# Moving x tiles and second weight halves from SyncE's DMA queue to ScalarE's

**Profile.** The page is one execution under the profiler, slowest core; times in us unless marked ns, Lnnn a source line. Parts: engine busy times, 40 slices in busy tenths (PEclk is TensorE's granted clock), DMA queues, the critical chain, the costliest instruction groups (busy, mean ns, idle before and its releaser), DMA issues.

```text
span 5293.6 us, 45857 instructions; the slowest of 8 cores (5223.2 to 5293.6 us)
## 1 busy us (share of the span) xinstructions
PE 3435.2 (65%) x14380; PEld 1295.2 (24%) x14380; DVE 1684.9 (32%) x3093; ACT 1942.3 (37%) x2677; POOL 521.5 (10%) x916
## 2 busy tenths in 40 slices
PE   1157777667788847777555555666667677677762
PEld 1022323344454512222111111111121121121210
DVE  3222121443222143343124444333333223222226
ACT  0012222222222212222234343555546556556750
POOL 1100000000000000010122111110101111001110
PEclk9978888778777867877666666777778777788875
DMA  8733333211111033333200101001110110110000
GB/s 200 192 104 122 124 112 109 79 60 40 40 41 41 17 119 135 109 134 116 78 27 29 38 31 38 18 22 45 38 36 20 36 45 16 39 40 26 33 23 23
DMA packets 219359, 343.27 MB, mean 65 GB/s; under 512 B 88755, under 2 KB 119475, under 8 KB 219126
## 3 DMA queue, kind: packets, MB, share of 16 engines
q1 hardware_dynamic: 140198, 242.80, 13.8%
q0 software_dynamic: 25552, 80.76, 4.6%
q10 hardware_dynamic: 53376, 16.78, 1.3%
HBM read 260.60 MB, written 75.50 MB: 63 GB/s over the span
## 4 chain that ended last, share of the span: by engine, by line
PE 42%; DVE 18%; ACT 17%; issue 10%; DMA 8%; POOL 3%; DVEq 1%; SPq 0%; ACTq 0%; POOLq 0%
ACT arena_b L1271 9%; PE psQ L684 9%; PE pc L724 5%; PE pc L1240 4%; ACT k_sb L1271 4%; PE psQ L1068 4%; PE psQ L1264 3%; PE pc L1058 2%; POOL arena_b L1280 2%; DVE stat L811 2%; PE psQ L1316 2%; PE psQ L1321 2%; DVE arena_b L808 1%; DVE k_sb L808 1%; DVE stat L569 1%
## 5 line engine op out<-in xcount | busy, mean ns | idle before, releaser
L1271 ACT ACTIVATE arena_b<-psQ,negC 128x1024 bf16<-128x1024 f32 x792 | 863.7, 1152 | 457.5 <-PE psQ L1264 406.0
L684 PE MATMUL psQ<-arena_b 128*128 128x512 bf16 x2048 | 585.4, 441 | 143.3 <-ACT arena_b L700 45.1
L1240 PE MATMUL pc<-arena_b,v_sb 128*65 128x512 bf16 x1584 | 552.0, 434 | 102.4 <-POOL arena_b L1280 102.1
L1264 PE MATMUL psQ<-arena_b 64*128 64x512 bf16 x1528 | 345.7, 443 | 298.6 <-ACT arena_b L1271 199.9
L1327 DVE COPY arena_f<-psQ 64x512 f32<-64x512 f32 x64 | 43.7, 682 | 1388.4 <-PE psQ L1316 1388.4
L1271 ACT ACTIVATE k_sb<-psQ,negC 128x1024 bf16<-128x1024 f32 x360 | 416.6, 1157 | 22.5 <-PE psQ L1264 22.2
L1068 PE MATMUL psQ<-arena_b,k_sb 128*128 128x256 bf16 x2176 | 334.2, 307 | 25.3 <-ACT arena_b L1073 19.6
L724 PE MATMUL pc<-arena_b 128*128 128x512 bf16 x1024 | 267.1, 430 | 100.0 <-DMA arena_b<-wvB_s 53.4
L684 PEld LDWEIGHTS psQ<-arena_b 128*128 128x128 bf16 x2048 | 205.3, 109 | 471.0 <-issue 359.9
L1280 POOL TENSOR_SCALAR_AFFINE_SELECT arena_b<-arena_b 128x512 bf16<-128x512 bf16 x352 | 207.7, 617 | 1140.1 <-ACT arena_b L1271 1135.1
L691 ACT ACTIVATE arena_b<-psQ 128x512 bf16<-128x512 f32 x256 | 152.6, 596 | 447.8 <-PE psQ L684 207.3
(11 more groups left out here) (173 smaller groups left out, 4127.6 us busy)
## 6 DMA issues: line engine op xcount, KB each, us to landing
arena_f<-x SPq DMA_DIRECT2D x64, 512.0 KB, 6.1
arena_f<-xs SPq DMA_DIRECT2D x64, 512.0 KB, 4.6
arena_b<-wkT_s SPq DMA_DIRECT2D x16, 1024.0 KB, 8.2
arena_b<-wqT_s SPq DMA_DIRECT2D x16, 1024.0 KB, 7.0
arena_b<-wvT_s SPq DMA_DIRECT2D x16, 1024.0 KB, 6.7
xs<-arena_f POOLq DMA_DIRECT2D x32, 512.0 KB, 3.4
arena_b<-wkB_s SPq DMA_DIRECT2D x16, 1024.0 KB, 7.1
arena_b<-wqB_s SPq DMA_DIRECT2D x16, 1024.0 KB, 7.5
```

The source lines that it names most:

```text
L684: p.op("tensor", lambda e_, b=bank, ws=wslot, dc=dc, ec=ec: e_.matmul(b.ap()[:, :], wbuf[:, ws, dc % 4, ec * 128:(ec + 1) * 128], lnxT[:, ...
L1240: p.op("tensor", lambda e_, hh=hh, kc=kc, h=h, att=att, pos=pos, kcnt=kcnt: e_.matmul(pb[4 + hh].ap()[0:65, :], v_sbB[:, kc, h, :], att, s ...
L1264: p.op("tensor", lambda e_, b=bank, hh=hh, ks=kslots[ksl], koff=koff, pr=pr: e_.matmul(b.ap()[:, :], ks[hh * 64:(hh + 1) * 64, koff:koff + ...
L1271: p.op("scalar", lambda e_, ap=AP2[pos % 3], half=half: e_.activation(ap[:, :, :], psQ.ap()[:, half * 1024:(half + 1) * 1024], AF.Exp, bia ...
```

**Timings so far.**

| | us |
|---|---|
| time before, median of 2 runs (5259.19 to 5308.38) | 5283.78 |
| the profiled execution | 5295.19 |
| its span, core 6, the slowest | 5293.6 |
| spans of the eight cores | 5223.2 to 5293.6 |
| TensorE matmuls busy | 3435.2 (65%) |
| ScalarE busy | 1942.3 (37%) |
| VectorE busy | 1684.9 (32%) |
| matmuls of K and Q passes (L684), 2048 | 585.4 |
| matmuls of V passes (L724), 1024 | 267.1 |

**Computes.**

```python
x = x + attn_a(layernorm(x), w_q, w_k, w_v, w_o)      # causal, one head of width 1024
x = x + ffn(layernorm(x), ...)                        # 1024 -> 64, 16 inner, -> 1024
x = x + attn_b(layernorm(x), Wq, Wk, Wv, Wo, gamma, beta)   # causal, 16 heads of 64
x = x + ffn(layernorm(x), ...)
# attn_a: q, k, v = x @ w_q.T, x @ w_k.T, x @ w_v.T; softmax(q k^T / 32, causal) v; @ w_o.T
# attn_b: the same per head, scores / 8, then heads @ Wo plus its input, a layer norm
#         with gamma and beta
# layernorm: (x - mean) / sqrt(var + 1e-5) over the last axis
# x: (8, 4096, 1024) float32
```

**Modification.** The second half of each pass's weights, and all x tiles of `phase_a`, are issued from ScalarE's instruction stream, into its DMA queue, instead of SyncE's. First halves stay on SyncE. Sizes, buffers, semaphores and the place of each call in the program stay as they are.

```diff
         def load_half(slot, mat_s, half):
-            p.wait("sync", PE, slot_pe_rel[slot])
-            dma("sync", wbuf[:, slot, :, :],
+            eng = "sync" if half == 0 else "scalar"
+            p.wait(eng, PE, slot_pe_rel[slot])
+            dma(eng, wbuf[:, slot, :, :],
                 mat_s.rearrange("c p d -> p c d")[:, half * 4:(half + 1) * 4, :],
                 wsems[slot])
             slot_uses[slot] += 1
...
         def chunk_ln_part1(tc):
             stv = stat.ap()
             for stt in range(4):
-                p.wait("sync", DVE, x_aff_rel[stt])
+                p.wait("scalar", DVE, x_aff_rel[stt])
                 r0 = tc * TOKC + stt * 128
-                dma("sync", xsl(stt), xsrc[r0:r0 + 128, :], xsems[stt])
+                dma("scalar", xsl(stt), xsrc[r0:r0 + 128, :], xsems[stt])
```

**Estimate beforehand.** TensorE was taken to bound the K, Q and V projection stages except at joints between passes. The sum was 5284 + 162 (K-to-Q joints) + 36 (other second-half waits), about 5480 us, range 5400 to 5560.

**Outcome.** Slower: a run takes 3.3% more time than it did.

The changed kernel takes 5430.19 us (median of 11 runs, 5419.15 to 5525.18) beside 5282.86 us for the kernel before (10 runs on the same chip). The ratio is 1.0326, with a 95% interval of 1.0272 to 1.0381: slower by 3.3%.

The account below looks back on a forecast made before the run.

Parts of the forecast that it names:

- The K-to-Q joint: Change from K's to Q's matmuls, seven chunks in two stages: 11.6 us more at each of 14, 162 us.
- The chain: At K to Q: x tile at 512.5, statistics end near 523.3, then half issued, TensorE resumes 529.2, ends 533.4 against 521.75.
- the delay of the statistics: At K to Q, first x tile after 4.6 us, at 512.5; statistics start 3.1 us later than at 509.35.
- The V joint: Q to V and last K to Q: 18 waits for second halves sharing transfer engines, 2 us each, 36 us.
- Late x tiles: At K to Q, x loads stand behind all K-pass evacuations on ScalarE, so statistics start 3.1 us later.
- The strongest rival: At K to Q, x arrives at once, later groups run warm, queues share freely: joint 7 us, total 5375 us; within 2%: 7%.

**Why the prediction was right.**

**The main cause.** TensorE works through each chunk of 512 tokens in three passes, with the weights of K, Q and V; a joint is the step from one pass to the next. The matmuls of K and Q go in groups of eight into two banks in turn, which ScalarE must empty (evacuate) before the third group. The x tiles are the next chunk's input, four loads of 512 KB. The edit put the second half of Q's weights (1 MB) behind two activations that wait for the layer norm statistics of the next chunk, in the stream of ScalarE, which takes its instructions in order. TensorE's waits for this half rose from 59.9 to 253.1 us over the span, which is more than the whole loss of 172 us (3.26% of 5283 us). With the queues as changed, but the x tiles issued ahead of the K pass and Q's half ahead of the statistics, the loss was 0.6%. With nothing issued from ScalarE and SyncE merely held until the statistics were done, TensorE stood 16.38 us at the joint, and the kernel was 2.0% slower (5341 and 5348 us against 5233 to 5245).

The Trainium skill, page "PSUM — Partial Sum Buffer", section "Engine vs sequencer instructions", says that ScalarE's, VectorE's and GpSimdE's queues are strict FIFO. The traces agree: Q's half left 0.47 us after the first statistics activation began, 14 us after the slot that it fills was free.

What the terms came to in each kernel (us over the span, mean of cores 2 to 5, on which V's matmuls took 253 to 258 us in every one):

| kernel | wait for Q's half | for V's | for K's | for ScalarE's evacuation | K and Q matmuls | sum over before | measured |
|---|---|---|---|---|---|---|---|
| before | 57.4 | 99.3 | 0 | 49.8 | 569.4 | | |
| changed | 256.8 | 140.4 | 0.3 | 2.2 | 548.5 | +172 | +3.3% |
| changed, x tiles back on SyncE | 238.3 | 141.3 | 18.9 | 2.4 | 563.3 | +188 | +3.3% |
| changed, second halves back on SyncE | 115.5 | 100.0 | 0 | 5.7 | 555.4 | +1 | -0.2% |
| changed, x tiles ahead of the K pass, Q's half ahead of the statistics | 110.7 | 140.4 | 4.3 | 6.5 | 556.3 | +42 | +0.6% |
| changed, V's and K's second halves back on SyncE | 257.9 | 98.5 | 0 | 2.1 | 548.2 | +131 | +2.3% |
| before, SyncE held at Q's half | 236.8 | 99.0 | 0 | 2.4 | 546.1 | +108 | +2.0% |
| changed, Q's half ahead of x tiles and statistics | 117.3 | 138.3 | 2.5 | 126.0 | 581.8 | +190 | +3.8% |

1% is 52 us. The sums agree with the measured times within 0.4%.

**The K-to-Q joint, predicted at 11.6 us fourteen times, 162 us.** The chain was right link by link: x tiles late, statistics later, then the half on its way, then TensorE. It cost 131 us, 9.4 us a joint. In the terms of the table the prediction had 15.6 us more at a joint for the half, 3.9 less for the evacuation and nothing for the matmuls; measured were 14.2 more, 3.4 less and 1.5 less. Two things were mis-sized. The first is the delay of the statistics, put at 3.1 us. The first x tile was expected 4.6 us after the last evacuation of the K pass; it left 1 us before that evacuation ended (534.21 against 535.19), and took 3.84 us. ScalarE's wait for the statistics grew from 12.17 to 13.70 us at that joint; over the seven joints and all cores its mean rose from 12.2 to 13.8 us in the first stage and from 13.7 to 14.4 in the second, by 1.6 and 0.7. The second is the matmuls, which took 1.5 us a joint less over the span once the second stop was gone; their clock is told below.

In the second stage three maxima of K norms stand on VectorE before the sums, and hide a part of the x tile's delay. Before the change (timeline), then after it:

```profile
2119.59 0.30 ACT L582 ACTIVATE stat<-stat,epsb 128x4 f32<-128x4 f32 x1 [13.86 <-DVE stat L578]
```

```profile
2232.57 0.68 DVE L532 TENSOR_REDUCE nmax<-psQ 1x1 f32<-1x512 f32 x1
...
2233.85 1.23 DVE L566 SCALAR_TENSOR_TENSOR arena_b<-arena_f 128x1024 bf16<-128x1024 f32 x1
...
2244.53 0.30 ACT L583 ACTIVATE stat<-stat,epsb 128x4 f32<-128x4 f32 x1 [13.86 <-DVE stat L579]
```

At this joint all of the delay is hidden: ScalarE waits 13.86 us both times. The two stages lost about the same nevertheless. On cores 2 to 5 the time from the first transpose to the last V matmul rose from 622.6 to 709.7 us in the first stage, by 87, and from 646.5 to 728.0 in the second, by 82; the prediction's terms give 99 for each.

**The V joint, an estimate of 2 us each.** V's second half used to lead its queue; now it shares the transfer engines with K's next first half. Its wait rose from 100.1 to 138.1 us over 16 passes, 2.4 us each. With V's and K's halves back on SyncE it was 98.5 us, and the loss fell from 3.3 to 2.3%. The prediction charged 2 us at 18 places, 36 us in all, and this was near. The Trainium skill, page "DMA: Bandwidth & Descriptors", section "Issuing engines are not separate DMA queues", says that transfers of different engines interleave on the same 16 DMA engines, and that only issue time is saved. The trace agrees: 1 MB alone landed in 5.3 us, two at once on two queues in 8.6 and 8.0. Behind one another on SyncE's queue, before the change, V's half took 5.67 us and both had landed after 9.0: the same bandwidth, with the awaited half first.

**The x tiles.** Late x tiles were charged 3.1 us a joint, in a chain where the half waits for the statistics. There they do cost, though less: with the x tiles in time and the half still behind the statistics (the kernel with SyncE held) the K-to-Q joints cost 109 us instead of 131. What I expected of them alone, a loss of 1%, failed: with only the x tiles on ScalarE the kernel was as fast as before (0.9981, 0.9919 to 1.0042). That expectation added the delays of a joint. TensorE before made two stops there, 3.71 and 3.94 us; with late x tiles alone it makes one of 9.13 and a rest of 0.20, and the matmuls after it take 1.89 instead of 3.57 us. With the x tiles alone put back on SyncE nothing was gained (1.0326). The waits for Q's half fell by 18.5 us, but K's second half, beside 3 MB of the other queue's transfers, was waited for 18.6 us more, and the K and Q matmuls took 15 us more.

**The strongest rival, a joint of 7 us ending near 5375 us.** It had the x tiles there at once, TensorE resuming 18.5 us after the K pass, and the slow third group gone. The last part is real: the matmuls gave back 21 us on cores 2 to 5. But the statistics were late, and TensorE resumed at 554.67, 19.4 us after the pass. At 9.4 us the joint came out midway between the prediction and this rival. The rival's total also left out the V joint (its queues share freely), which cost 41 us.

**TensorE's clock.** Granted clock and PE busy time of stretches (us; columns: length, busy time and count of PE, PEld, DVE, ACT, POOL, then the clock as a share of full speed, the DMA share and GB/s), before the change:

```profile
513.63:517.80 4.17, 4.17 (x12) 1.38 (x12) 3.96 (x5) 0.00 (x0) 0.00 (x0) 0.65 0.44 168
521.75:525.30 3.55, 3.55 (x9) 1.04 (x9) 1.31 (x2) 0.82 (x2) 1.08 (x2) 0.50 0.24 78
```

and in the changed kernel:

```profile
554.67:559.00 4.33, 4.33 (x11) 1.54 (x12) 0.00 (x0) 1.08 (x2) 0.54 (x1) 0.50 0.00 0
559.00:562.30 3.30, 3.30 (x12) 1.05 (x10) 0.00 (x0) 1.09 (x2) 0.54 (x1) 0.66 0.14 45
```

Before, the group after the second stop ran at 0.50 of full speed, the lower of the two levels, 1.2 GHz. After the change a single slow run follows the 17.42 us stop. At this joint that gives next to nothing back: the last eight matmuls ran at 0.66 or better instead of 0.50, but the first twelve at 0.50 instead of 0.65, and 20 took 7.69 us after, 4.17 + 3.57 before. Over the span it gave back the 21 us of the table. One V pass took 18.05 us instead of 15.52 after its longer wait (granted clock 0.77 instead of 0.90), but over the span V's matmuls took the same, 267.3 and 267.1 us.

**What to carry to other kernels.**

A transfer moved to another engine's queue also moves into that engine's program order: before moving it, list what stands ahead of it there and what those instructions wait for. Prefetches whose point is to leave early belong on an engine that has nothing else to wait for, or ahead of the work that does. In this kernel a second queue brought no bandwidth: a transfer that someone waits for should lead its queue, and not run beside one that nobody needs yet.

**What the runs showed of the hardware that was not expected.**

- Taking one cause of a delay away can move the stop rather than remove it. Issuing Q's half first shortened its wait from 253.1 to 125.6 us over the span and raised that for the evacuation from 4.0 to 125.9, because the x tiles behind the half landed after 10.35 us instead of 3.84. The loss was 3.8%, not less.
- 1 MB landed in 5.3 us alone, in 8.6 us beside another 1 MB, and in 11.7 us (K's second half, x tiles back on SyncE) beside 3 MB on the other queue. None of these waits shows up as load on the profile's average: in the changed kernel's page the transfer engines are below 40% busy in every slice but the first two.
- A stop of 9.13 us in one piece cost TensorE hardly more than stops of 3.71 and 3.94 us with 12 matmuls between them: the eight matmuls of the next group took 1.89 us in the first case and 3.57 in the second. With the 12 matmuls ahead of them, stops and matmuls came to 16.1 us against 15.4 at this joint, and over the span the difference was nil.
- A transfer on ScalarE's queue left while the engine was still at the evacuation ahead of it: the first x tile was issued at 534.21, the K pass's last evacuation ended at 535.19. Q's half left at 549.36, while the second statistics activation ran (549.28 to 549.49). In both cases the transfer stood behind the waits of the instructions ahead of it, and not behind the end of their work.
